# Attention scores of a graph network: running maximum read from PSUM, VectorE's steps reordered, sums moved to VectorE

## What was changed

The running maximum takes its new scores from the wide PSUM bank and no longer from their copy in SBUF; ScalarE's copy now waits for the maximum. VectorE's order within a unit becomes low half, sum, maximum, shift, with the group's other steps behind them. All sums but 4 go to VectorE (before, 32 of 64 were GpSimd's). The scores run 11 units ahead, the shift and the exp three units ahead where they ran two, and the probabilities and their low halves have four slots. The order of the wide and narrow banks' users, of the layer's change and of the layer norm's steps is adapted to it. In the diff, `hi` and `exp` stand in ScalarE's loop, the second loop is VectorE's, the third TensorE's.

```diff
-    LEADS = 10
+    LEADS = 11
+    SLOTS = 4
...
-    prob = [sb(f"probabilities{u}", [P, 2, CH], F32, early) for u in range(2)]
+    with ExitStack() as in_place:
+        prob = [sb(f"probabilities{r}", [P, 2, CH], F32, in_place) for r in range(SLOTS)]
+    pl = [sb(f"probabilities_lo{r}", [P, 2, CH], F32R, early) for r in range(SLOTS)]
     ph = [sb(f"probabilities_hi{u}", [P, 2, CH], F32R, early) for u in range(2)]
-    pl = [sb(f"probabilities_lo{u}", [P, 2, CH], F32R, early) for u in range(2)]
...
     def sum_on_gpsimd(u):
         l, _, p = unit(u)
-        return p in ((1, 3, 5) if l == 0 else (1, 2, 3, 5, 6))
+        return p in (() if l == 0 else (4,))
...
         def keep_scores(u):
             act.wait_ge(s_wide, nth(WIDE, f"S{u}"))
+            ge(act, s_max, maxima(u))
             ge(act, s_sub, u - PAIRS + 1)
...
         for s in range(UNITS):
...
+            if s + 1 < UNITS and s != PER - 1:
+                hi(s + 1)
+            if s + 3 < UNITS and not PER - 3 <= s < PER:
+                exp(s + 3)
+            if turned is not None and turned % TPC >= 1:
+                n_hi(turned)
+            if not lead and s + LEADS < UNITS:
+                keep_scores(s + LEADS)
...
         def chunk_max(u):
...
-            dve.wait_ge(s_taken, nth(WIDE, f"S{u}"))
+            dve.wait_ge(s_wide, nth(WIDE, f"S{u}"))
             if p == 1:
+                dve.wait_ge(s_taken, nth(WIDE, f"S{u - 1}"))
...
-            nc.vector.tensor_tensor(rmax[:, :, :], first[:, :, :], sT[p][:, :, :], ALU.max).then_inc(s_max, 1)
+            nc.vector.tensor_tensor(rmax[:, :, :], wide[WIDE.index(f"S{u}") % 2].rearrange("p (a n) -> p a n", a=2),
+                                    first[:, :, :], ALU.max).then_inc(s_max, 1)
...
         def shift(u):
...
-            ge(dve, s_hi, u - 1)
-            ge(dve, s_lo, u - 1)
-            nc.vector.tensor_tensor(prob[u % 2][:, :, :], sT[u % PAIRS][:, :, :],
+            ge(dve, s_att, u - SLOTS + 1)
+            nc.vector.tensor_tensor(prob[u % SLOTS][:, :, :], sT[u % PAIRS][:, :, :],
                                     ob0[:, None, :].broadcast_to([P, 2, CH]), ALU.subtract).then_inc(s_sub, 1)
...
         def lo(u):
             dve.wait_ge(s_hi, u + 1)
-            ge(dve, s_att, u - 1)
...
-            rest(pl[u % 2][:, :, :], prob[u % 2][:, :, :], ph[u % 2][:, :, :]).then_inc(s_lo, 1)
+            rest(pl[u % SLOTS][:, :, :], prob[u % SLOTS][:, :, :], ph[u % 2][:, :, :]).then_inc(s_lo, 1)
...
         for s in range(UNITS):
...
-            if ahead and not turn:
-                shift(s + 2)
-            if ahead and turn:
+            if last_of_group and s + 3 < UNITS and s != PER - 3:
                 group_max(G + 1)
                 diagonal(G + 1)
...
+            if s % PAIRS == PAIRS - 2:
+                group_sum(G)
+            lo(s)
+            if s + 2 < UNITS and not PER - 2 <= s < PER:
                 add_up(s + 2)
...
+            if not lead and s + LEADS < UNITS:
+                chunk_max(s + LEADS)
...
+            if s + 3 < UNITS and not PER - 3 <= s < PER:
+                shift(s + 3)
...
-            if s + 1 < UNITS and s != PER - 1 and not (ahead and turn):
-                lo(s + 1)
...
         for s in range(UNITS):
...
+            new_max = s % PAIRS == PAIRS - 3 and s + 3 < UNITS and s != PER - 3
...
+            if new_max:
+                max_turned(G + 1)
+            if s % PAIRS == PAIRS - 2:
+                sum_turned(G)
             if not lead and s + LEADS < UNITS:
                 score(s + LEADS)
...
-            if turning and s + 2 < UNITS and s != PER - 2:
+            if new_max:
                 broadcast(G + 1)
-            if turning:
-                sum_turned(G)
...
             attend(s)
-            if s % PAIRS == PAIRS - 3 and s + 3 < UNITS and s != PER - 3:
-                max_turned(G + 1)
```

More of the change, by code:

```diff
@@ L63 @@
 WIDE = ("V0_0", "G0_0", "S0", "S1", "S2", "S3", "S4", "S5", "G0_1", "S6", "S7", "V0_1", "S8", "V0_2", "S9", "G0_2",
-        "S10", "S11", "V0_3", "S12", "S13", "G0_3", *(f"S{u}" for u in range(14, 32)),
-        "G1_0", "S32", "S33", "S34", "S35", "V1_0", "S36", "S37", "G1_1",
-        "V1_1", "G1_2", "S38", "S39", "V1_2", "V1_3", "G1_3", *(f"S{u}" for u in range(40, 64)))
+        "S10", "S11", "S12", "V0_3", "S13", "S14", "G0_3", *(f"S{u}" for u in range(15, 32)),
+        "G1_0", "S32", "S33", "S34", "S35", "V1_0", "S36", "G1_1", "S37",
+        "V1_1", "G1_2", "V1_2", "S38", "S39", "V1_3", "G1_3", *(f"S{u}" for u in range(40, 64)))
 WIDE_SPLIT = tuple(name for name in WIDE if name[0] != "S")
-NARROW = ("s0", "x0", "x1", "x2", "s1", "x3", "x4", "x5", "x6", "s2", "x7", "x8", "x9", "x10", "x11", "s3",
[2 rows of a table removed]
+NARROW = ("s0", "x0", "x1", "x2", "x3", "s1", "x4", "x5", "x6", "x7", "s2", "x8", "x9", "x10", "x11", "s3",
[2 rows of a table added]
           "t11", "p11", "t12", "t13", "p12", "t14", "p13", "t15", "p14", "p15")
@@ L227, in quick_program @@
         wg_raw = [sb(f"gat_weight_raw{l}", [P, KT, 2 * D], F32, staged) for l in range(LAYERS)]
+        wt_l = [sb(f"gat_weight_turned_lo{l}", [P, 2, KT, D], F32R, staged) for l in range(LAYERS)]
         wt_h = [sb(f"gat_weight_turned_hi{l}", [P, 2, KT, D], F32R, staged) for l in range(LAYERS)]
-        wt_l = [sb(f"gat_weight_turned_lo{l}", [P, 2, KT, D], F32R, staged) for l in range(LAYERS)]
-    prob = [sb(f"probabilities{u}", [P, 2, CH], F32, early) for u in range(2)]
+    with ExitStack() as in_place:
+        prob = [sb(f"probabilities{r}", [P, 2, CH], F32, in_place) for r in range(SLOTS)]
+    pl = [sb(f"probabilities_lo{r}", [P, 2, CH], F32R, early) for r in range(SLOTS)]
     ph = [sb(f"probabilities_hi{u}", [P, 2, CH], F32R, early) for u in range(2)]
-    pl = [sb(f"probabilities_lo{u}", [P, 2, CH], F32R, early) for u in range(2)]
     rmax = sb("running_max", [P, 2, CH], F32, early)
@@ L419, in rows_due @@
         if l == 0:
-            if g in (0, 1) and i % 2 == 0:
-                return g * TPC + i // 2
+            if g in (0, 1) and i in (0, 2, 3, 4):
+                return g * TPC + (0, 2, 3, 4).index(i)
             if g == 2 and i < TPC:
@@ L629, in add_up @@
             ge(pool, s_sump, units_summed(u - 1, True))
-            nc.gpsimd.tensor_tensor(rtot[:, :, :], rtot[:, :, :], prob[u % 2][:, :, :], ALU.add).then_inc(s_sump, 1)
+            nc.gpsimd.tensor_tensor(rtot[:, :, :], rtot[:, :, :], prob[u % SLOTS][:, :, :], ALU.add).then_inc(s_sump, 1)
         def mask_unit(u):
@@ L640, in mask_unit @@
             tiles = slice(2 * (u % 2), 2 * (u % 2) + 2)
-            nc.gpsimd.tensor_tensor(prob[u % 2][:, :, :], prob[u % 2][:, :, :], mask[n % 3][:, tiles, :],
+            nc.gpsimd.tensor_tensor(prob[u % SLOTS][:, :, :], prob[u % SLOTS][:, :, :], mask[n % 3][:, tiles, :],
                                     ALU.mult).then_inc(s_msk, 1)
@@ L659, in widen @@
                 pool.wait_ge(s_att, UNITS)
-            elif t == 12:
-                pool.wait_ge(s_lo, UNITS)
             elif t == 15:
@@ L736, in exp @@
             act.wait_ge(s_sub, u + 1)
-            nc.scalar.activation(prob[u % 2][:, :, :], prob[u % 2][:, :, :], ACT.Exp).then_inc(s_exp, 1)
+            nc.scalar.activation(prob[u % SLOTS][:, :, :], prob[u % SLOTS][:, :, :], ACT.Exp).then_inc(s_exp, 1)
         def hi(u):
@@ L741, in hi @@
             ge(act, s_att, u - 1)
-            if u == 0:
-                act.wait_ge(s_m, 2)
-            copy(ph[u % 2][:, :, :], prob[u % 2][:, :, :]).then_inc(s_hi, 1)
+            if u < 2:
+                act.wait_ge(s_m, u + 1)
+            copy(ph[u % 2][:, :, :], prob[u % SLOTS][:, :, :]).then_inc(s_hi, 1)
         def cast(t):
@@ L817, in scalar @@
         cast(4)
+        exp(0)
         values(0, 1)
-        exp(0)
         keep_scores(8)
+        exp(1)
         values(0, 2)
         cast(5)
-        exp(1)
         keep_scores(9)
         hi(0)
+        exp(2)
         queries(0, 2)
+        keep_scores(10)
         cast(6)
@@ L831, in scalar @@
             l = s // PER
[L832 to L856, removed]
+            lead = PER - LEADS <= s < PER
+            turned, before_it = rows_projected_in(s), rows_projected_in(s - 1)
             if s == PER:
@@ L860, in scalar @@
                 values(1, 1)
+                rows_hi(NT - 4)
                 queries(1, 2)
-                for t in range(NT - TPC, NT):
-                    rows_hi(t)
+                rows_hi(NT - 3)
+                rows_hi(NT - 2)
+                values(1, 2)
+                rows_hi(NT - 1)
                 keep_scores(38)
                 keep_scores(39)
-                values(1, 2)
                 values(1, 3)
+                exp(32)
                 queries(1, 3)
-                exp(32)
                 keep_scores(40)
@@ L873, in scalar @@
                 hi(32)
+                exp(34)
+                keep_scores(42)
                 act.wait_ge(s_w1raw, 16)
```

(220 more changed lines are left out.)

2 lines of the change are left out of this document (removed), and 4 rows, old and new, of the table NARROW.

## The program it belongs to

```python
def _gat_layer(x, W, adj):
    proj = x @ W
    Wh, Ws = jnp.split(proj, 2, axis=-1)
    scores = Wh @ Ws.T
    a = jax.nn.softmax(scores, axis=-1) * adj
    out = a @ Wh
    out = out + x
    return jax.nn.leaky_relu(out, NEG_SLOPE)
...
x = _layernorm(x + _L0_gnn_ref(x, adj, L0_gnn_W_stack), axis=-1)   # two such layers
x = _layernorm(x + _L1_gnn_ref(x, adj, L1_gnn_W), axis=-1)
x = _layernorm(x + _L2_gnn_ref(...), axis=-1)
x = _layernorm(x + _L3_gnn_ref(...), axis=-1)
```

## The kernel as it stood

| | |
|---|---|
| Device time, median of 3 runs | 932.93 us (932.27 to 939.52) |
| Profiled execution: own time, span | 932.28 us, 930.4 us |
| TensorE busy, weight loads | 750.4 us (81%), 645.7 us (69%) |
| VectorE, ScalarE, GpSimd busy | 666.6 us (72%), 386.2 us (42%), 296.7 us (32%) |
| TensorE's granted clock, mean | 0.91 |
| Chain that ended last | TensorE 40%, VectorE 32%, issue 16%, ScalarE 9% |

### Profiler output for the unedited kernel

How to read it: one execution, slowest core, us unless ns; L and a number is a source line. 1 busy time by engine, 2 the same in 40 slices (tenths; PEclk the granted TensorE clock), 3 DMA queues, 4 the chain that set the end, 5 groups by cost and what they waited for, 6 DMA issues and landing times.

```text
span 930.4 us, 11421 instructions
## 1 busy us (share of the span) xinstructions
PE 750.4 (81%) x4130; PEld 645.7 (69%) x4130; DVE 666.6 (72%) x926; ACT 386.2 (42%) x523; POOL 296.7 (32%) x187
## 2 busy tenths in 40 slices
PE   7997868778777788887867778567658999999995
PEld 6876757667667676776756667457646777888984
DVE  3458877886886773677788788779756776787545
ACT  3564535445446552444435554444432324122111
POOL 0015324424423520345344245353706610000400
PEclk9999988988989898988888899788889999999998
DMA  6564633432433240033223241152336822121002
GB/s 214 193 208 131 162 110 91 158 113 92 118 87 117 76 142 6 1 90 112 70 81 101 79 130 35 35 128 68 93 75 130 177 86 86 57 68 35 1 30 66
DMA packets 129984, 89.63 MB, mean 96 GB/s; under 512 B 102912, under 2 KB 123264, under 8 KB 125824
## 3 DMA queue, kind: packets, MB, share of 16 engines
q1 hardware_dynamic: 129920, 88.82, 33.5%
HBM read 46.86 MB, written 16.78 MB: 68 GB/s over the span
## 4 chain that ended last, share of the span: by engine, by line
PE 40%; DVE 32%; issue 16%; ACT 9%; DMA 2%; DVEq 0%; SPq 0%; ACTq 0%; POOL 0%; POOLq 0%
PE scores L1637 29%; DVE probabilities_lo L1053 11%; DVE probabilities L1119 7%; PE outputs L1637 6%; DVE running_max L1097 5%; ACT scores_kept L693 3%; ACT probabilities L737 3%; PE narrow L1637 2%; PE narrow L1647 2%; DMA adjacency_row<-in_adj 1%; DVE keep L1177 1%; DVE keep L1163 1%; DVE zb L1158 1%; ACT adjacency_row L693 1%; DVE running_sum L1132 1%
## 5 line engine op out<-in xcount | busy, mean ns | idle before, releaser
L1637 PE MATMUL outputs<-values,probabilities_hi 128*128 128x256 f32 x1024 | 221.9, 317 | 81.9 <-DVE probabilities_lo L1053 63.0
L641 POOL TENSOR_TENSOR probabilities<-probabilities,mask 128x1024 f32<-128x1024 f32 x64 | 163.9, 2560 | 294.0 <-DVE running_sum L1128 158.2
L1637 PEld LDWEIGHTS outputs<-values,probabilities_hi 128*128 128x128 f32 x1024 | 186.0, 222 | 97.5 <-DVE probabilities_lo L1053 75.8
L737 ACT ACTIVATE probabilities<-probabilities 128x1024 f32<-128x1024 f32 x64 | 67.8, 1059 | 235.1 <-DVE probabilities L1119 235.1
L1637 PE MATMUL outputs<-values,probabilities_lo 128*128 128x256 f32 x512 | 159.2, 311 | 0.0
L1097 DVE TENSOR_TENSOR running_max<-running_max,scores_kept 128x1024 f32<-128x1024 f32 x48 | 109.4, 2279 | 50.8 <-ACT scores_kept L693 50.8
L1637 PE MATMUL scores<-pm,adjr 128*128 128x512 f32 x512 | 133.7, 402 | 2.3 <-DVE zb L1447 1.4
L1053 DVE TENSOR_TENSOR probabilities_lo<-probabilities,probabilities_hi 128x1024 fp32r<-128x1024 f32 x64 | 131.2, 2050 | 4.3 <-ACT probabilities_hi L693 4.3
L630 POOL TENSOR_TENSOR running_sum<-running_sum,probabilities 128x1024 f32<-128x1024 f32 x32 | 76.6, 2395 | 116.5 <-ACT probabilities L737 116.5
L1637 PEld LDWEIGHTS outputs<-values,probabilities_lo 128*128 128x128 f32 x512 | 113.5, 222 | 0.0
L1637 PEld LDWEIGHTS scores<-pm,adjr 128*128 128x128 f32 x512 | 92.6, 189 | 20.6 <-DVE zb L1447 1.9
(11 more groups left out here) (184 smaller groups left out, 1058.9 us busy)
## 6 DMA issues: line engine op xcount, KB each, us to landing
adjacency_row<-in_adj SPq DMA_DIRECT2D x32, 1024.0 KB, 5.5
adjacency_halves<-adjacency_row SPq DMA_DIRECT2D x16, 512.0 KB, 3.2
features_scratch<-xs SPq DMA_DIRECT2D x32, 128.0 KB, 1.9
xres<-features_scratch SPq DMA_DIRECT2D x32, 128.0 KB, 2.1
keep<-in_x SPq DMA_DIRECT2D x4, 512.0 KB, 8.9
xres<-in_x SPq DMA_DIRECT2D x16, 128.0 KB, 2.0
self_term_scratch<-rst SPq DMA_DIRECT2D x16, 128.0 KB, 1.7
rin<-self_term_scratch SPq DMA_DIRECT2D x16, 128.0 KB, 2.2
```

The source lines that it names most:

```text
L641: nc.gpsimd.tensor_tensor(prob[u % 2][:, :, :], prob[u % 2][:, :, :], mask[n % 3][:, tiles, :], ALU.mult).then_inc(s_msk, 1)
L737: nc.scalar.activation(prob[u % 2][:, :, :], prob[u % 2][:, :, :], ACT.Exp).then_inc(s_exp, 1)
L1637: return nc.tensor.matmul(o, l, r, start=start, stop=stop)
```

## On the chip

Faster: a run takes 10.6% less time than it did.

The changed kernel takes 835.18 us (median of 4 runs, 833.38 to 838.17) against 934.07 us for the kernel before: a ratio of 0.8936, 95% interval 0.8886 to 0.8986, or 99 us.

The account below looks back on a forecast made before the run. The prediction took VectorE and its path to TensorE to bound the loop over the 64 units. Savings of 59 and 48 us less 34 gave net 73; three quarters, about 53, led to 880 us, range 845 to 918.

Parts of the forecast that it names:

- The three terms of the sum: VectorE's loop over 64 units: 56 maxima save 59 us, 64 low halves save 48, 28 sums from GpSimd add 34.
- VectorE's list bounds the loop: Loop over 64 units: VectorE and its path to TensorE set the end; TensorE's largest wait, for low halves, was 55.4 us.
- their net of 73 us: VectorE's work in the loop: savings on maxima and low halves, less the moved sums, come to 73 us.
- The discount of a quarter: Whole kernel: three quarters of 73 us counted, about 53, since layer change, group turns and layer 2's norm steps stay.
- the four slots and the third unit of lead: Unit loop: they give exp, sum, mask and high half over one unit of time, keeping that chain away from TensorE.
- The feared loss: Wide banks held for maximum plus copy, VectorE waiting on scores before each shift: ends near 955 us; slower given 0.09.

## Review

### Why the prediction was wrong

The main cause of the 99 us: VectorE is busy for 95 us less, because its maxima and low halves hardly stand still beside GpSimd any more (109 us less between them, against 34 us more for the sums it took over), and with the new order none of that turned into waiting (idle 263.8 us before, 259.8 after).

What held. The forecast said that VectorE's steps with two SBUF operands stand still while GpSimd runs. The trace before shows it: a maximum of 3.16 us started 0.09 us after a mask of 2.17 us, and after the change, with the scores read from PSUM, maximum and mask run side by side at 1.23 and 2.15 us. The Trainium skill's page "SBUF — State Buffer" says under "Who interferes with whom" that a VectorE instruction with two SBUF inputs contends with a GpSimd instruction that reads SBUF, and that one with at most one SBUF input does not, outside VectorE's two-port modes. In the whole trace before, 38 of 56 maxima and 30 of 64 low halves are long, each beside a GpSimd step and ending one free duration (1.2 us) after it, to within 0.3 us; after the change it is no maximum and 3 low halves. The three terms of the sum were right to within 2 us: maximum 59.7 us saved (59 forecast), low half 49.5 (48), sums 34.0 added (34). That VectorE's list bounds the loop held in part: time freed on it reached the end in full only with the new order.

What failed was the step behind the terms: that their net of 73 us is all that VectorE gains, and that only three quarters of it would reach the end, put at 53 us (three quarters of 73 are 55).

- The net was mis-sized. VectorE's busy time fell by 94.9 us, not 73. Other steps with operands in SBUF also met GpSimd less often: adding the input in layer 2 fell from 18.4 to 8.6 us, the norm's scaling from 12.8 to 6.8, the rectifier from 19.1 to 15.6. Before the change the first stood at a mean of 1151 ns a step with a shortest of 411 ns, and 6 of its 16 steps were held up beside a GpSimd step; after it, 1 was. None of the three was in the sum. Two of them before, and the first after:

```profile
L1177 DVE TENSOR_TENSOR keep<-keep,xres 128x256 f32<-128x256 f32 x16 | 18.4, 1151 | 0.1
L1196 DVE TENSOR_SCALAR xs<-keep,mv,rstd 128x256 f32<-128x256 f32 x16 | 12.8, 801 | 3.6 <-DMA features_scratch<-xs 3.5
```

```profile
L1165 DVE TENSOR_TENSOR keep<-keep,xres 128x256 f32<-128x256 f32 x16 | 8.6, 538 | 0.4
```

- The discount of a quarter was wrong: the time fell by 99 us, all of the 94.9 and 4 more. It was taken because the change of layer, the group turns and the norm steps of layer 2 stay as they are, but among these the input's addition and the norm's scaling became 16 us shorter. What decides is whether the freed time turns into idle time, and that is a matter of order. With the maximum from PSUM alone, 79 us of VectorE's time were freed and 33 reached the end (901.4 us); with the sums moved as well, the kernel took 908.7 us; with the low half then put ahead of the sum and the high half ahead of the scores' copy, 858.9, at the same busy time.
- The forecast credited the four slots and the third unit of lead (shift and exp three units ahead where they ran two) with keeping exp, sum, mask and high half away from TensorE. With two slots and two units of lead the order alone gave 50 of the 74 us between 908.7 and 835.2. Slots, lead and the other moves make the rest together; which of them does is open.
- The maximum was priced by its duration only. The page before also had 50.8 us of idle time ahead of it, waiting for ScalarE's copy. With the copy read again in the new order and the shift put ahead of the maximum, at 1340 ns a maximum, the kernel took 889.8 us; with PSUM and the same order, 819.6. VectorE's busy time differs by 2 us between these two and its idle time by 66. So in the new order the read from PSUM is worth 70 us mostly as a wait that is gone, not as time in which the maximum stands still.
- TensorE was left out of the sum. It is busy for 36 us less in the loop with the same matmuls, its granted clock 0.95 where it was 0.88, and idle for 75 us less. That the clock rose because the idle time fell is argued, not shown: no run held one and moved the other. The 50 us of the two moved places came without it, at a granted clock in the loop of 0.92 without the move and 0.91 with it; between the 889.8 and the 819.6 us it rose from 0.91 to 0.94.

The feared loss, wide banks held for maximum and copy so that VectorE waits on scores ahead of its shift, came, but small: VectorE's maxima waited 25.8 us for scores just ahead of the shift, half of their wait for the copy before, and ScalarE's copies waited 18.8 us for maxima. With the shift put ahead of the maximum the wait for scores fell to 14.7 us and the kernel took 819.6 us, 16 less than the change as made.

### What to carry to other kernels

Price a step on a shared engine by its duration and by the idle time ahead of it, and ask of all the time that you free what the engine's list does next: it is gained only if the next step in order is ready. Where steps of two engines were seen to hold each other up, put those of one engine back to back, and its steps with a PSUM operand beside the other engine's work; then give the chain of other engines (here mask, high half) that much of the list to run under. A row of one shape whose mean is far above its shortest step can mark a step that stands still inside its instruction (here the long maxima and low halves all lay beside a GpSimd step), and every such row belongs in the sum.

### What was not expected of the hardware

GpSimd's help is worth less than its time. In the kernel before, its sum of 128x1024 takes 2.4 us where VectorE's takes 1.22. With 28 sums given back to GpSimd in the new order, 34 us of work, VectorE's busy time fell by only 5 us. The low half went from 1277 to 1489 ns (13.5 us in all), the norm's scaling from 6.8 to 13.1 us and the rectifier from 15.6 to 21.2: 12 low halves were long where 3 had been, each beside a GpSimd step.

The norm's scaling has only one tensor operand, in SBUF (beside two scalars for each row), and is held up all the same: in the kernel before, its steps take from 394 to 2205 ns, and the 5 long ones of the 16 each lay beside a GpSimd step.
